# Stacking the low and the high part of a 64-row unit on the 128 rows of the array

**Profiler page.** One profiled execution on the slowest core, in us unless ns is written; L12 is line 12 of the kernel. 1 busy time (PEld: TensorE's weight loads), 2 busy tenths in 40 slices (PEclk: granted clock), 3 DMA queues, 4 the chain that ended last, 5 costly groups with the idle time before them and its releaser, 6 DMA issues.

```text
span 221.0 us, 6425 instructions
## 1 busy us (share of the span) xinstructions
PE 201.1 (91%) x2438; PEld 161.9 (73%) x2438; DVE 166.9 (76%) x307; ACT 134.3 (61%) x292; POOL 163.4 (74%) x202
## 2 busy tenths in 40 slices
PE   7556776979999999999999999999999999998994
PEld 7433443676968788696969697878878796978983
DVE  6886898899978878878788777977987778734231
ACT  3567565658665875668664967387648644454350
POOL 7786797997967799769986897789796965633240
PEclk9955899799999999999999999999999999999999
DMA  5879839153526051705262243511240101000101
GB/s 135 290 224 351 263 116 342 38 191 98 165 92 199 28 184 57 260 5 169 71 201 86 81 159 112 180 64 59 84 134 8 66 3 49 3 0 3 47 0 47
DMA packets 22213, 25.77 MB, mean 117 GB/s; under 512 B 2664, under 2 KB 18088, under 8 KB 22056
## 3 DMA queue, kind: packets, MB, share of 16 engines
q1 hardware_dynamic: 21616, 24.85, 34.3%
q10 hardware_dynamic: 568, 0.53, 0.7%
HBM read 10.69 MB, written 2.10 MB: 58 GB/s over the span
## 4 chain that ended last, share of the span: by engine, by line
PE 81%; DVE 13%; issue 1%; ACT 1%; DMA 1%; SPq 1%; POOL 0%; DVEq 0%; POOLq 0%
PE out_ps L989 20%; PE unit_ps L945 15%; PE unit_ps L947 13%; PE unit_ps L946 13%; PE g_ps L966 11%; DVE A L781 7%; PE out_ps L1016 4%; PE turn_ps L1002 3%; PE unit_ps L1057 2%; DVE h L822 1%; DMA v_stk<-v_sp 1%; ACT gate L583 1%; DVE wgu_lo L841 1%; DVE of_head L848 1%; SPq L280 1%
## 5 line engine op out<-in xcount | busy, mean ns | idle before, releaser
L781 DVE TENSOR_TENSOR A<-g_ps,ins 128x1536 f32<-128x1536 f32 x48 | 84.3, 1757 | 16.9 <-PE g_ps L966 16.0
L388 POOL TENSOR_TENSOR A<-Gs,ins 128x512 f32<-128x512 f32 x48 | 62.9, 1310 | 17.0 <-ACT Gs L548 16.8
L945 PE MATMUL unit_ps<-xT_hi,wgu_hi 128*128 128x256 f32 x176 | 52.1, 296 | 2.1 <-DVE wgu_lo L841 1.1
L989 PE MATMUL out_ps<-A,cT_wide 128*32 128x128 f32 (+1 forms) x1024 | 50.4, 339 | 0.0
L946 PE MATMUL unit_ps<-xT_lo,wgu_hi 128*128 128x256 f32 x176 | 49.3, 280 | 0.0
L947 PE MATMUL unit_ps<-xT_hi,wgu_lo 128*128 128x256 f32 x176 | 49.3, 280 | 0.0
L394 POOL TENSOR_TENSOR h_lo<-h,h_hi 128x256 fp32r<-128x256 f32 x42 | 30.9, 739 | 23.0 <-ACT h_hi L604 23.0
L548 ACT ACTIVATE Gs<-g_ps 128x512 f32<-128x512 f32 x48 | 28.5, 593 | 21.1 <-PE g_ps L966 20.0
L989 PEld LDWEIGHTS out_ps<-A,cT_wide 128*32 128x32 f32 x1024 | 28.8, 112 | 15.2 <-issue 4.5
L966 PE MATMUL g_ps<-c_stk,v_stk 32*128 32x128 f32 (+1 forms) x512 | 28.8, 322 | 11.8 <-DVE A L781 9.1
L966 PEld LDWEIGHTS g_ps<-c_stk,v_stk 32*128 32x128 f32 x512 | 19.6, 197 | 24.5 <-DVE A L781 11.4
(11 more groups left out here) (70 smaller groups left out, 295.0 us busy)
## 6 DMA issues: line engine op xcount, KB each, us to landing
ins<-packed SPq DMA_DIRECT2D x29, 256.0 KB, 3.6
c_stk<-c_sp SPq DMA_DIRECT2D x48, 128.0 KB, 2.3
v_stk<-v_sp SPq DMA_DIRECT2D x48, 128.0 KB, 2.1
out<-res SPq DMA_DIRECT2D x16, 128.0 KB, 2.8
wgu<-gate_up SPq DMA_DIRECT2D x1, 1408.0 KB, 7.1
wd<-down SPq DMA_DIRECT2D x1, 640.0 KB, 4.8
ins<-packed ACTq DMA_DIRECT2D x2, 256.0 KB, 5.4
ins<-packed SPq DMA_DIRECT2D x2, 128.0 KB, 2.6
```

Source lines behind the costliest of these rows:

```text
L388: nc.gpsimd.tensor_tensor(by_batch(A[:, a_slot(h, w), RG - 1, :], w), by_batch(Gs[:, w, :], w), T(h, w).unsqueeze(1).broadcast_to([P, n, B ...
L781: nc.vector.tensor_tensor(by_batch(A[:, a_slot(h, w), 0:RG - 1, :].rearrange("p r n -> p (r n)"), w), by_batch(g_ps[:, 0:RG - 1, :].rearra ...
L945: nc.tensor.matmul(dest, w_hi, a_hi, start=first, stop=False)
L989: last = nc.tensor.matmul(out_ps[rg * QUAD:(rg + 1) * QUAD, mb * P:L], w_at, A[:, a_slot(h, w), rg, n * width:(n + 1) * width], start=((mb ...
```

**Starting point.**

| | before |
|---|---|
| median of 3 runs | 222.38 us (222.08 to 226.91) |
| the profiled execution | 222.93 us |
| its span in the profile | 221.0 us |
| TensorE (PE) busy | 201.1 us, 91% |
| VectorE (DVE) busy | 166.9 us, 76% |
| GpSimd (POOL) busy | 163.4 us, 74% |
| ScalarE (ACT) busy | 134.3 us, 61% |
| mean granted clock of TensorE | 0.961 |
| the chain that ended last | PE 81%, DVE 13%, the rest 6% |

**Computes.**

```python
INTER = 704
g = jnp.einsum('th,ih->ti', xf, gate_w) * gate_s
u = jnp.einsum('th,ih->ti', xf, up_w) * up_s
hdn = jax.nn.silu(g) * u
out = jnp.einsum('ti,hi->th', hdn, down_w) * down_s
...
x = x + jnp.tanh(g_xattn[0]) * _L0_xattn_ref(_layernorm(x), k, fside_S2_0, ctx_2048, ctx_2048, 8)
x = x + jnp.tanh(g_ffn[0]) * _L0_ffn_ref(_layernorm(x), gate_w, up_w, down_w, gate_s, up_s, down_s)
```

**Modification.** In the split pairs the last unit's low part of h is written by VectorE (`rest_low`) into partitions 0 to 63 of `h_hi`, below its high part. The 64 rows of the down weights are loaded twice, so that `wd_hi` holds them on both halves, and `wd_lo` has zeros below and the low part above. One product of this stack with `wd_hi` makes high x high and low x high, a second with `wd_lo` makes high x low. `h_high` of this unit handles 64 partitions instead of 128, GpSimd no longer makes this unit's `h_lo`, and `down_low`'s last piece is two instructions. The loads of the weights no longer wait for a memset.

```diff
--- before.py
+++ after.py
@@ -64,9 +64,9 @@
     return pair is not None and pair > 0
 
 
-def parts(pair, done):
-
-    return (pair // 2 - 1) * NU + done
+def lows(pair, done):
+
+    return (pair // 2 - 1) * FULL + done
 
 
 def landed(h):
@@ -140,7 +140,7 @@
         gate = sb("gate", [P, 2, TOK])
         h_all = sb("h", [P, NU, TOK])
         h_hi = sb("h_hi", [P, NU, TOK], F32R)
-        h_lo = sb("h_lo", [P, NU, TOK], F32R)
+        h_lo = sb("h_lo", [P, FULL, TOK], F32R)
         res = sb("res", [P, 2, L])
         scal = sb("scal", [P, SCAL])
         tanh_g = sb("tanh_g", [P, 2])
@@ -195,7 +195,7 @@
         unit_done, silu_ready = sem("unit_done"), sem("silu_ready")
         h_zeroed, h_ready, h_hi_ready, h_lo_ready = (
             sem("h_zeroed"), sem("h_ready"), sem("h_hi_ready"), sem("h_lo_ready"))
-        down_done, res_ready = sem("down_done"), sem("res_ready")
+        down_done, res_ready, rest_low_ready = sem("down_done"), sem("res_ready"), sem("rest_low_ready")
         res_free = [sem(f"res_free{s}") for s in range(2)]
 
         def x_row(h):
@@ -303,10 +303,10 @@
             load(4)
             stack_c(3)
             stack_v(3)
-            sp.wait_ge(zero_ready, 1)
             sp.dma_start(wd[:, 0:FULL, :], down_w[0:FULL * P, :].rearrange("(c p) n -> p c n", p=P)
                          ).then_inc(wd_loaded, 16)
-            sp.dma_start(wd[P - REST:P, FULL, :], down_w[FULL * P:INTER, :]).then_inc(wd_loaded, 16)
+            for lo in (0, P - REST):
+                sp.dma_start(wd[lo:lo + REST, FULL, :], down_w[FULL * P:INTER, :]).then_inc(wd_loaded, 16)
             sp.dma_start(wd_s[:, :], down_s).then_inc(wd_loaded, 16)
             load(5)
 
@@ -390,7 +390,7 @@
                                         ).then_inc(quarter_masked, 1)
 
             def h_low(pair, u):
-                pool.wait_ge(h_hi_ready, parts(pair, u + 1))
+                pool.wait_ge(h_hi_ready, units(pair - 2, u + 1))
                 nc.gpsimd.tensor_tensor(h_lo[:, u, :], h_all[:, u, :], h_hi[:, u, :].bitcast(F32), ALU.subtract
                                         ).then_inc(h_lo_ready, 1)
 
@@ -477,8 +477,6 @@
                 inverse_std1(upcoming(k))
                 if a is not None:
                     h_low(a, 1)
-                if has_split_down(b):
-                    h_low(b, 5)
                 v_low(upcoming(k))
                 inverse_std2(k - 1)
                 add_skip(k)
@@ -601,7 +599,8 @@
 
             def h_high(pair, u):
                 act.wait_ge(h_ready, units(pair, u + 1))
-                nc.scalar.activation(h_hi[:, u, :], h_all[:, u, :], ACT.Copy).then_inc(h_hi_ready, 1)
+                lo = P - REST if u == FULL else 0
+                nc.scalar.activation(h_hi[lo:P, u, :], h_all[lo:P, u, :], ACT.Copy).then_inc(h_hi_ready, 1)
 
             nc.scalar.dma_start(scal[:, :], scalars).then_inc(scal_loaded, 16)
             nc.scalar.dma_start(bias_heads[:, :, :], packed.rearrange("(h r) n -> r h n", r=P)[0:NH, :, BIAS:PACK]
@@ -659,7 +658,7 @@
 
             take_quarter(3, 0)
             spread_cT(3)
-            act.wait_ge(wd_loaded, 3 * 16)
+            act.wait_ge(wd_loaded, 4 * 16)
             act.wait_ge(tanh_ready, 1)
             nc.scalar.activation(wd_s[:, :], wd_s[:, :], ACT.Copy, scale=tanh_g[:, 1:2]).then_inc(wd_s_ready, 1)
             take_quarter(3, 1)
@@ -830,10 +829,24 @@
                 nc.vector.tensor_tensor(res[:, s, :], unit_ps[:, s, 0:L], x1[:, (pair + s) % XSLOTS, :], ALU.add
                                         ).then_inc(res_ready, 1)
 
+            def rest_low(pair):
+
+                dve.wait_ge(h_hi_ready, units(pair - 2, NU))
+                lo = P - REST
+                nc.vector.tensor_tensor(h_hi[0:REST, FULL, :], h_all[lo:P, FULL, :], h_hi[lo:P, FULL, :].bitcast(F32),
+                                        ALU.subtract).then_inc(rest_low_ready, 1)
+
             def down_low(n):
+
                 dve.wait_ge(wd_hi_ready, n + 1)
-                nc.vector.tensor_tensor(wd_lo[:, 2 * n:2 * n + 2, :], wd[:, 2 * n:2 * n + 2, :],
-                                        wd_hi[:, 2 * n:2 * n + 2, :].bitcast(F32), ALU.subtract).then_inc(wd_lo_ready, 1)
+                whole = slice(2 * n, min(2 * n + 2, FULL))
+                last = nc.vector.tensor_tensor(wd_lo[:, whole, :], wd[:, whole, :], wd_hi[:, whole, :].bitcast(F32),
+                                               ALU.subtract)
+                if whole.stop == FULL:
+                    lo = P - REST
+                    last = nc.vector.tensor_tensor(wd_lo[lo:P, FULL, :], wd[lo:P, FULL, :],
+                                                   wd_hi[lo:P, FULL, :].bitcast(F32), ALU.subtract)
+                last.then_inc(wd_lo_ready, 1)
 
             def gate_up_low(n):
                 dve.wait_ge(wgu_hi_ready, n + 1)
@@ -855,7 +868,7 @@
                                   members[:, :].rearrange("p (g b) -> p g b", b=BQ).unsqueeze(2)
                                   .broadcast_to([P, RG, NH, BQ])).then_inc(same_b_ready, 1)
             statistics1(1)
-            nc.vector.memset(wd[0:P - REST, FULL, :], 0.0).then_inc(zero_ready, 1)
+            nc.vector.memset(wd_lo[0:P - REST, FULL, :].bitcast(F32), 0.0).then_inc(zero_ready, 1)
             nc.vector.memset(h_all[0:P - REST, FULL, :], 0.0).then_inc(h_zeroed, 1)
             early_normalize1(1)
             statistics1(2)
@@ -918,6 +931,8 @@
                     times_up(b, 5)
                     mask_most(k, 2)
                     statistics2(k - 1)
+                    if has_split_down(b):
+                        rest_low(b)
                     if k == 4:
                         down_low(0)
                 else:
@@ -1040,17 +1055,28 @@
 
             def down(pair, s, part):
 
+
+
+
                 sl = slice(s * P, (s + 1) * P)
                 pe.wait_ge(h_ready, units(pair, max(NU - 1 + s, part[-1] + 1)))
                 if has_split_down(pair):
-                    pe.wait_ge(h_lo_ready, parts(pair, part[-1] + 1))
+                    if part[-1] == FULL:
+                        pe.wait_ge(rest_low_ready, pair // 2)
+                    pe.wait_ge(h_lo_ready, lows(pair, min(part[-1] + 1, FULL)))
                     pe.wait_ge(wd_lo_ready, 2 if part[-1] < NU - 2 else NU // 2)
+                    if part[-1] == FULL:
+                        pe.wait_ge(zero_ready, 1)
                 else:
                     pe.wait_ge(wd_scaled, part[-1] + 1)
                     if part[-1] == NU - 1:
                         pe.wait_ge(h_zeroed, 1)
                 for u in part:
-                    if has_split_down(pair):
+                    if has_split_down(pair) and u == FULL:
+                        nc.tensor.matmul(unit_ps[:, s, 0:L], h_hi[:, u, sl], wd_hi[:, u, :], start=False, stop=False)
+                        last = nc.tensor.matmul(unit_ps[:, s, 0:L], h_hi[:, u, sl], wd_lo[:, u, :], start=False,
+                                                stop=True)
+                    elif has_split_down(pair):
                         last = split_product(unit_ps[:, s, 0:L], h_hi[:, u, sl], h_lo[:, u, sl],
                                              wd_hi[:, u, :], wd_lo[:, u, :], u == 0, u == NU - 1)
                     else:
```

**Forecast.** TensorE was taken as the limit where the change acts. Terms: -1.7 us for products, +6 x 0.2 for waits, +0.1 for the split, sum -0.4, taken as -0.5: 221.9 us, range 220.6 to 222.9.

**After the run.** The kernel now needs 0.79% more time.

| | before | after |
|---|---|---|
| median of 22 runs | 222.94 us | 224.77 us |
| ratio, 95% interval | | 1.0079 [1.0051, 1.0108] |
| span of the profiled execution | 221.0 us | 224.6 us |
| products and other matmuls | 2438 | 2424 |

The account below looks back on a forecast made before the run.

Parts of the forecast that it names:

- adds up to 0.1 us once, on the chain: Splitting the last piece of wd_lo into two VectorE instructions was said to cost up to 0.1 us, once.
- The new wait in each round: TensorE waits for the last unit's low part of h, now on VectorE behind the statistics: about 0.2 us each round.
- The sixth pair that was counted: The prediction gave six of the seven split pairs the new wait of 0.2 us, all but the last.
- the estimate: Round at 181 us: statistics end at 181.33, subtraction ready at about 181.75 to 181.80, TensorE wants it at 181.57.
- The price of the subtraction: VectorE's subtraction for the last unit's low part: about 0.40 us, half of wd_lo's 0.79 us at twice the columns.
- The products saved: Two products fewer in each of seven pairs, 14 x 0.12 = 1.7 us of TensorE, all on the path.
- the whole 0.24 us stays: Last pair: VectorE is idle behind h, TensorE comes only at 216.79, so the saved 0.24 us is kept.
- The strongest other side: VectorE's subtraction starts later than the statistics row suggests; TensorE waits 0.5 us in six rounds, kernel takes 223.7 us.
- GpSimd freed of 0.7 us a round: GpSimd no longer makes the last unit's low part; the 0.7 us freed each round is on no path.
- VectorE's masking behind the subtraction: Masking at 181.70 on VectorE starts about 0.1 us later; TensorE needs it only at 184.29.

**Why the prediction was wrong.**

**The causes.** The change takes two products from each of seven pairs, 1.7 us of TensorE, and two things cost more than that. One is the cut of the last piece of `wd_lo` (the low part of the down weights) into two VectorE instructions, 128x256 and 64x256: 1.3 us, once. The other is a wait of TensorE in each of five rounds (the two steps of a pair of tiles) for the last unit's low part of h, which VectorE now makes behind the statistics of the second normalization: 2.6 us in all, 1.1 us more than the five rounds save. By the traces the cut is the larger net loss.

**The cut.** GpSimd's masking of 128x512 starts before the cut's second instruction, and this one, which reads both its inputs from SBUF (the on-chip memory), stands still until the masking is over: 1.42 us instead of 0.42 us. The delay passes through VectorE's order to h and stops TensorE for 1.63 us instead of 0.34 us. The cut alone, put into the kernel before, made it slower by 0.64% [0.20, 1.07], about 1.4 us, where the whole change lost 1.8 us. Taking the cut out of the changed kernel gave 1.23 us back in the trace; its time stayed 1.4 us [0.4, 2.4] above before, an interval too wide to show that gain, and too wide to say how the timed loss divides. With GpSimd's masking replaced by a memset, which reads nothing, the second instruction took 0.42 us.

The prediction had this step as a term, "adds up to 0.1 us once, on the chain". No row gave the 0.1 us, and the prediction did not ask what GpSimd does at that moment. This step failed: 0.1 us was said, 1.3 us was measured. The row that warned of it was there in the trace of before: beside the one instruction of `wd_lo` GpSimd's masking took 1.65 us, and 1.3 us elsewhere. The Trainium skill, SBUF — State Buffer, section Who interferes with whom, states that a VectorE instruction with two SBUF inputs contends with a GpSimd instruction that reads SBUF but not with one that only writes it, that what they contend for is held as an exclusive lock, and that the order of issue decides who blocks. These traces agree: 1.42, 1.51 and 1.52 us behind a masking, 0.42 us beside the memset; and with VectorE first, GpSimd's masking took 1.67 us.

**The new wait in each round** was foreseen in kind and place, and this term failed too, by its size: 0.2 us in each of six rounds was said, 1.2 us in all; 0.39, 0.60, 0.60, 0.67 and 0.32 us were measured, 2.6 us in five. The sixth pair that was counted has no scores (the next tile's first products) ahead of its last products, and no such wait. The 0.2 us was read from one round alone, that at 181 us, where GpSimd has no `v_sp` (the low part of v, which also reads SBUF) under way. In before `v_sp` runs across the end of the statistics in four of the five rounds, and in two of them the subtraction stood behind it in the changed kernel: 0.70 us for an instruction of 0.42. In the round at 161 us the statistics themselves came 0.35 us later against the scores, by an idle time of VectorE whose cause the trace does not show. In the two rounds left the subtraction was ready about when the estimate said (0.64 and 0.71 us behind the start of the scores, where 0.61 to 0.66 was said). In all five TensorE's first product started another 0.1 us behind its end, a hand-over that the estimate left out. The price of the subtraction, 0.40 us, came near the measured 0.42 us by luck: it was half of a 0.79 us step of an instruction that had itself stood still for 0.2 us beside GpSimd, and that takes 0.68 us undisturbed.

Either of the two terms, at its measured size, would alone have put the forecast above its range: 1.2 us more for the cut, or 1.4 us more for the rounds, on 221.9 us, where the range ended at 222.9 us. With the subtraction ahead of the statistics and `wd_lo` in one instruction together, the kernel took 0.9980 [0.9943, 1.0018] of before: the loss is gone, and no gain can be measured, since about 1.1 us of new waits come in place of the old ones.

**The products saved** were sized rightly at about 0.12 us each. In the five rounds the two products fewer save 0.29 us each time from the first product to `mix`, the convolution's products that follow (0.63 us instead of 0.92), 1.4 us in all; the waits eat that and 1.1 us more. Of the two pairs at the end, where VectorE is idle, the first keeps its 0.23 us. In the last, where "the whole 0.24 us stays" was said, only 0.11 us stays: VectorE's first residual addition follows the products of the pair's first tile, and only one product fewer lies ahead of it. Another 0.1 us goes between and behind the two pairs, so the tail is 0.23 us shorter in all.

**The strongest other side** was named as waits of 0.5 us in six rounds, 223.7 us. The waits came at that size, in five rounds; the cut at 84 us, not named there, was added to it.

**GpSimd freed of 0.7 us a round** was on no path, as said: TensorE waits for it nowhere after 60 us. VectorE's masking behind the subtraction started 0.1 to 0.5 us later, and TensorE had no wait for it either.

The sum as measured in the two traces: 1.3 us for the cut, 1.1 us net for the five rounds, 0.2 us won in the tail, 2.2 us in all; the timed difference is 1.8 us, between 1.1 and 2.4 us by its interval. The forecast stood on the 222.38 us of three runs of before; with 22 runs it is 222.94 us, so 0.56 us of the distance from 221.9 to 224.77 us is the starting value and not the change.

**What to carry to other kernels.**

Before an instruction is cut in two, or a new one with two SBUF inputs is put on VectorE, look at what GpSimd has under way at that moment: the small piece pays for all that is left of GpSimd's instruction (here 1.0 us for one of 1.4 us), and what was one claim becomes two chances to be second. Work saved on the limiting engine is worth nothing where a product that it needs has been moved to an engine whose order makes it come late; the place in that order decides (here 1.5 us in the traces, between behind and ahead of the statistics), and ahead of other work it delays that work in turn. Here the cut was not needed at all: a real low part in the rows that it kept at zero only adds the low x low term. And where a step comes back in many rounds, its price is read from several of them: the one round read here was one without GpSimd's `v_sp`.

**What was not expected of the hardware.**

A blocked instruction does not show as idle but as a longer one: VectorE's 1.42 us and GpSimd's 1.67 us count as busy. The sign to look for is the same form with two durations, and an end that follows the other engine's by a constant: 0.28 us behind GpSimd's in three cases of the changed kernel (84.28 behind 84.00, 85.71 behind 85.43, 114.21 behind 113.93). Whoever starts first keeps going, even by 0.06 us (the masking began at 82.46 us, the second instruction of `wd_lo` at 82.52 us, and that one stood still), so which of the two pays can change with a shift of a fraction of a microsecond.
